# Two attentions in a loop: rope on one engine, and filling products dealt out anew around the turned maxima

### What does this kernel compute?

```python
def apply_rope(x):                       # q and k of the self attention
    even, odd = (x[..., 0::2], x[..., 1::2])
    rot = jnp.stack((even * cos - odd * sin, even * sin + odd * cos), axis=-1)
    return rot.reshape(x.shape)

q, k, v = jnp.split(x @ qkv_w.T + qkv_b, 3, axis=-1)     # then split in heads
q, k = (apply_rope(q), apply_rope(k))
tokens = tokens + merge_heads(masked_attn(q, k, v, valid)) @ out_w.T + out_b
query, src = rmsnorm(tokens, sq_norm_w), rmsnorm(seq_tokens, s_norm_w)
...                                      # cq from query, ck and cv from src
attended = merge_heads(masked_attn(cq, ck, cv, svalid)) @ mha_out_w.T + mha_out_b
update = attended * valid_rows
gate = jax.nn.sigmoid(jnp.concatenate([tokens, update], axis=-1) @ gate_w.T + gate_b)
tokens = tokens + gate * update
h = rmsnorm(tokens, ffn_norm_w)
g, val = jnp.split(h @ gu_w.T + gu_b, 2, axis=-1)
return tokens + jax.nn.silu(g) * val @ down_w.T + down_b
```

### Which lines change?

Rope is now done by VectorE alone: GpSimd's products with the sine (`sines`) are gone, and the helper `rope` becomes `rope_products` and `rope_sum`, which VectorE runs at other places among its maxima. On TensorE, four filling products that were split two and two around the turned maxima are split three and one, and in three places one of the three is done between the values and the second pair's scores. The source's keys and values are computed as four products of 256 columns where they were two of 512. One `kv_out` and one `weigh` move on VectorE.

```diff
-                def sines(m):
-                    for t in range(NT):
-                        pool.wait_ge(qk_ok, at(m, 2, t + 1))
-                        turned(nc.gpsimd, t, 0).then_inc(rsin_ok, 1)
...
                     mean_to_rstd(b + 1, 0)
-                    sines(b + 1)
                     key_biases(b + 1)
...
-                def gate_up(b, m, bank, parts=(0, 1)):
+                def gate_up(b, m, bank, steps=range(4)):
+                    for step in steps:
+                        part, kt = divmod(step, NT)
...
-                def keys_and_values(n, tt, kts):
-                    return project(KV_BANKS[tt], 0, tt, srcT, w_min, L, 2 * L, kts)
+                def keys_and_values(n, tt, steps):
+                    for step in steps:
+                        part, kt = divmod(step, NT)
+                        m = project(KV_BANKS[tt], part * L, tt, srcT, w_min, (1 + part) * L, L, (kt,))
+                    return m
...
# TensorE, self attention
-                                keys_and_values(n, 0, (0,))
+                                keys_and_values(n, 0, (0, 1))
                         if (where, g) == ("turned", 0) and tail:
-                            keys_and_values(n, 0, (1,)).then_inc(kv_ps, 1)
+                            keys_and_values(n, 0, (2,))
...
                         if (where, g) == ("first pair", 0) and tail:
                             pe.wait_ge(upd_ok, at(b, 2, 2))
                             turn(FILL, upd, updT_ps)
+                            keys_and_values(n, 0, (3,)).then_inc(kv_ps, 1)
                         if (where, g) == ("second pair", 0) and tail:
                             pe.wait_ge(updT_ok, b + 1)
-                            gate(b, 0, (0, 1))
+                            gate(b, 0, (0, 1, 2))
                         if (where, g) == ("turned", 1) and tail:
-                            gate(b, 0, (2, 3))
+                            gate(b, 0, (3,))
                         if (where, g) == ("second pair", 1) and tail:
-                            gate(b, 1, (0, 1))
+                            gate(b, 1, (1, 2))
+                        if (where, g) == ("first pair", 1) and tail:
+                            gate(b, 1, (0,))
                         if (where, g) == ("turned", 2) and tail:
-                            gate(b, 1, (2, 3)).then_inc(gate_ps, 1)
+                            gate(b, 1, (3,)).then_inc(gate_ps, 1)
                         if (where, g) == ("second pair", 2) and tail:
                             pe.wait_ge(z_ok, at(b, 2, 2))
-                            keys_and_values(n, 1, (0,))
+                            keys_and_values(n, 1, (0, 1, 2))
                         if (where, g) == ("turned", 3) and tail:
-                            keys_and_values(n, 1, (1,)).then_inc(kv_ps, 1)
+                            keys_and_values(n, 1, (3,)).then_inc(kv_ps, 1)
...
# TensorE, cross attention
+                        if where == "first pair" and g in (1, 2) and rest:
+                            pe.wait_ge(hid_ok, at(f, MT, 5 + g))
+                            gate_up(f, 5 + g, GU_BANKS[5 + g], steps=(0,))
                         if where == "second pair" and g < 3 and rest:
                             if g == 0 and ahead:
                                 pe.wait_ge(v_ok, n + 1)
-                            pe.wait_ge(hid_ok, at(f, MT, 5 + g))
-                            gate_up(f, 5 + g, GU_BANKS[5 + g], parts=(0,))
+                                pe.wait_ge(hid_ok, at(f, MT, 5))
+                            gate_up(f, 5 + g, GU_BANKS[5 + g], steps=(0, 1, 2) if g == 0 else (1, 2))
                         if where == "turned" and g >= 1 and rest:
-                            gate_up(f, 4 + g, GU_BANKS[4 + g], parts=(1,))
+                            gate_up(f, 4 + g, GU_BANKS[4 + g], steps=(3,))
...
# VectorE
-                def rope(m, tt):
+                def rope_products(m, tt):
                     dve.wait_ge(qk_ok, at(m, 2, tt + 1))
-                    turned(nc.vector, tt, 1)
-                    nc.vector.tensor_tensor(QKc[:, tt, :], QK[:, tt, :], rope_cos[:, tt, :], ALU.mult).then_inc(rcos_ok, 1)
-                    dve.wait_ge(rcos_ok, at(m, 2, tt + 1))
-                    dve.wait_ge(rsin_ok, at(m, 2, tt + 1))
+                    for e in range(2):
+                        turned(nc.vector, tt, e)
+                    nc.vector.tensor_tensor(QKc[:, tt, :], QK[:, tt, :], rope_cos[:, tt, :], ALU.mult).then_inc(rope_ok, 1)
+
+                def rope_sum(m, tt):
+                    dve.wait_ge(rope_ok, at(m, 2, tt + 1))
                     nc.vector.tensor_tensor(QS[:, tt, :, 0:HD], ..., ALU.add).then_inc(qp_ok, 1)
...
# VectorE, self attention
                     update(b)
+                    gain(n + 2)
+                    maxima(n, 0, 1, 0)
                     kv_out(n, 0)
-                    gain(n + 2)
-                    for half in range(2):
-                        maxima(n, 0, 1, half)
+                    maxima(n, 0, 1, 1)
...
                     weigh(n + 1, 5)
-                    weigh(n + 1, 6)
                     clear(0)
                     divide(n, 0, 3)
+                    weigh(n + 1, 6)
...
# VectorE, cross attention
                     qk_add(n, 0)
+                    rope_products(n, 0)
                     qk_add(n, 1)
-                    rope(n, 0)
                     maxima(b, 1, 1, 0)
+                    rope_sum(n, 0)
                     add_v(n)
                     maxima(b, 1, 1, 1)
-                    rope(n, 1)
+                    rope_products(n, 1)
+                    rope_sum(n, 1)
```

More of the change, by code:

```diff
@@ L810, in build @@
             X1_ok, X1T_ps, X1T_ok = sem2("X1_ok"), sem2("X1T_ps"), sem2("X1T_ok")
-            qkv_ps, qk_ok, v_ok, rsin_ok, rcos_ok, qp_ok = (sem2(n) for n in
-                ("qkv_ps", "qk_ok", "v_ok", "rsin_ok", "rcos_ok", "qp_ok"))
+            qkv_ps, qk_ok, v_ok, rope_ok, qp_ok = (sem2(n) for n in
+                ("qkv_ps", "qk_ok", "v_ok", "rope_ok", "qp_ok"))
             QKT_ps, QKT_ok = sem2("QKT_ps"), sem2("QKT_ok")
@@ L994, in _ @@
                 mean_to_rstd(0, 1)
-                pool.wait_ge(rope_in, 32)
-                sines(0)
                 pool.wait_ge(qp_ok, 2)
@@ L1312, in turn_values @@
                     m.then_inc(Og_ps, 1)
-                def gate_up(b, m, bank, parts=(0, 1)):
[L1316 to L1323, removed]
+                def gate_up(b, m, bank, steps=range(4)):
+                    for step in steps:
+                        part, kt = divmod(step, NT)
+                        if m == 0 and step == 0:
+                            pe.wait_ge(X3T_ok, b + 1)
+                        c0 = part * HID + m * P
+                        i_ = nc.tensor.matmul(ps[bank][:, part * C:(part + 1) * C], w_gu[:, kt, c0:c0 + P],
+                                              X3T[:, kt, :], start=(kt == 0), stop=(kt == 1))
+                    if 3 in steps:
                         i_.then_inc(gu_ps, 1)
@@ L1473, in last_fill @@
                             pe.wait_ge(hid_ok, at(f, MT, 6 + g))
-                            gate_up(f, 6 + g, GU_BANKS[6 + g], parts=(0,))
+                            gate_up(f, 6 + g, GU_BANKS[6 + g], steps=(0, 1, 2))
                         if where == "turned" and g in (1, 2):
-                            gate_up(f, 5 + g, GU_BANKS[5 + g], parts=(1,))
+                            gate_up(f, 5 + g, GU_BANKS[5 + g], steps=(3,))
                         if (where, g) == ("turned", 3):
@@ L1522, in _ @@
                 for tt in range(NT):
-                    keys_and_values(0, tt, (0, 1)).then_inc(kv_ps, 1)
+                    keys_and_values(0, tt, range(4)).then_inc(kv_ps, 1)
                 pe.wait_ge(X1_ok, 1)
@@ L1926, in _ @@
                     qk_add(0, tt)
-                    rope(0, tt)
+                    rope_products(0, tt)
+                    rope_sum(0, tt)
                 add_v(0)
```

### What does the profiler show before the change?

The page is one execution under the profiler, slowest core; times in us unless marked ns, Lnnn a source line. Parts: engine busy times, 40 slices in busy tenths (PEclk is TensorE's granted clock), DMA queues, the critical chain, the costliest instruction groups (busy, mean ns, idle before and its releaser), DMA issues.

```text
span 1709.7 us, 33668 instructions
## 1 busy us (share of the span) xinstructions
PE 1570.0 (92%) x11982; PEld 1065.6 (62%) x11982; DVE 1186.0 (69%) x2823; ACT 853.8 (50%) x1596; POOL 307.5 (18%) x492
## 2 busy tenths in 40 slices
PE   6899995778999999999999999999999999999998
PEld 5666662345666666666666666666666666666666
DVE  2599996557767676767676767676767676767653
ACT  4588883334545454545454545454545454545452
POOL 4366662010101010102020202020202020202010
PEclk9999997689999999999999999999999999999999
DMA  6344443011010101010101010101010101010100
GB/s 205 132 172 177 179 172 142 26 34 50 8 59 6 58 7 58 6 58 6 58 6 58 6 58 6 58 6 57 7 54 11 50 14 48 16 47 17 46 13 13
DMA packets 39713, 94.33 MB, mean 55 GB/s; under 512 B 4928, under 2 KB 20704, under 8 KB 39424
## 3 DMA queue, kind: packets, MB, share of 16 engines
q1 hardware_dynamic: 36496, 85.95, 14.4%
q0 software_dynamic: 2176, 7.22, 1.2%
q10 hardware_dynamic: 1008, 0.73, 0.1%
HBM read 56.14 MB, written 37.75 MB: 55 GB/s over the span
## 4 chain that ended last, share of the span: by engine, by line
PE 50%; issue 13%; DVE 12%; ACT 8%; POOL 1%; ACTq 0%; DVEq 0%; POOLq 0%
PE bank L1246 11%; PE bank L1321 10%; PE bank L1226 9%; ACT Pt L1049 6%; PE bank L1332 5%; PE bank L1241 3%; DVE QS L1688 3%; DVE QX L1688 3%; PE bank L1269 3%; PE bank L1301 2%; PE bank L1340 2%; PE bank L1235 1%; PE bank L1219 1%; DVE QKc L1655 1%; PE bank L1310 1%
## 5 line engine op out<-in xcount | busy, mean ns | idle before, releaser
L1049 ACT ACTIVATE Pt<-bank 128x1024 f32<-128x1024 f32 x256 | 262.2, 1024 | 247.4 <-PE bank L1246 247.4
L1246 PE MATMUL bank<-QKT 32*128 32x256 f32 x2048 | 296.5, 407 | 24.3 <-ACT Pt L1049 10.1
L1241 PE MATMUL bank<-QKT 32*128 32x256 f32 x2048 | 275.2, 406 | 2.6 <-ACT QKT L1037 2.6
L1246 PEld LDWEIGHTS bank<-QKT 32*128 32x128 f32 x2048 | 178.2, 187 | 150.8 <-ACT Pt L1049 72.8
L1321 PE MATMUL bank<-X3T,w_gu 128*128 128x256 f32 x1024 | 250.9, 384 | 12.3 <-DVE VP L1664 11.6
L1321 PEld LDWEIGHTS bank<-X3T,w_gu 128*128 128x128 f32 x1024 | 186.1, 191 | 40.6 <-DVE VP L1664 17.2
L1688 DVE TENSOR_REDUCE QS<-bank 128x4 f32<-128x1024 f32 x128 | 155.1, 1222 | 57.7 <-PE bank L1241 57.7
L1688 DVE TENSOR_REDUCE QX<-bank 128x4 f32<-128x1024 f32 x128 | 153.3, 1218 | 40.2 <-PE bank L1241 40.2
L1241 PEld LDWEIGHTS bank<-QKT 32*128 32x128 f32 x2048 | 167.9, 187 | 16.9 <-issue 10.4
L960 POOL TENSOR_TENSOR rstd<-mse,mhalf 128x1 f32<-128x1 f32 x32 | 18.9, 607 | 876.0 <-DVE mse L1751 876.0
L1042 ACT ACTIVATE QKT<-bank 128x256 f32<-128x256 f32 x128 | 49.2, 384 | 245.8 <-PE bank L1269 245.8
(11 more groups left out here) (274 smaller groups left out, 2652.0 us busy)
## 6 DMA issues: line engine op xcount, KB each, us to landing
o<-stored SPq DMA_DIRECT2D x68, 512.0 KB, 3.2
stored<-o SPq DMA_DIRECT2D x64, 512.0 KB, 2.6
src<-in_fside SPq DMA_DIRECT2D x17, 256.0 KB, 2.7
X<-in_x SPq DMA_DIRECT2D x16, 256.0 KB, 6.6
out_dram<-res SPq DMA_DIRECT2D x15, 256.0 KB, 2.2
qrow<-in_cond SPq DMA_DIRECT2D x17, 128.0 KB, 3.3
w_gu<-in_gu_wT POOLq DMA_DIRECT2D x1, 2048.0 KB, 12.3
w_down<-in_down_wT POOLq DMA_DIRECT2D x1, 1024.0 KB, 14.3
```

Source lines behind the costliest of these rows:

```text
L1049: nc.scalar.activation(Pt[:, g % 2, 2 * pair:2 * pair + 2].rearrange("p j t c -> p (j t c)"), psum[:, 4 * 512:6 * 512], ACT.Exp).then_inc( ...
L1241: return nc.tensor.matmul(ps[j][:, qt * C:(qt + 1) * C], QKT[j * HP:(j + 1) * HP, g, qt * P:(qt + 1) * P], QKT[j * HP:(j + 1) * HP, g, C:2 ...
L1246: return nc.tensor.matmul(ps[4 + j % 2][:, kt * C:(kt + 1) * C], QKT[j * HP:(j + 1) * HP, g, C + kt * P:C + (kt + 1) * P], QKT[j * HP:(j + ...
```

### What were the times without the change?

| | before |
|---|---|
| time, median of 3 runs (range) | 1721.77 us (1721.62 to 1724.51) |
| the profiled execution: own time, span | 1711.56 us, 1709.7 us |
| busy: TensorE (PE) / VectorE (DVE) / ScalarE (ACT) / GpSimd (POOL) | 92% / 69% / 50% / 18% |
| chain that ended last: PE / issue / DVE / ACT / POOL | 50% / 13% / 12% / 8% / 1% |
| exponent (L1049), 256 times, mean of one | 1024 ns |
| maxima (L1688), 128 times each for QS and QX, mean of one | 1222 ns, 1218 ns |
| granted TensorE clock, mean | 0.981 |

### Faster or slower?

Faster: a run takes 1.7% less time than it did.

The kernel takes 1693.39 us (median of 4 runs, 1690.13 to 1697.5), where it took 1721.80 us: ratio 0.9833, 95% interval 0.9808 to 0.9857. The forecast was 1694 us, in a range from 1681 to 1711.

A forecast was written before the change was run, and what follows sets the result against it. TensorE was taken to bound the loop. Self attention 0.6 to 0.9 us plus cross attention about 1.0 was summed as 1.6 to 2.2 us a unit; near 14.5 units gave 24 to 32, taken as 28: 1694 us, range 1681 to 1711.

The forecast's parts named there:

- all 28 us into units: Whole loop: 1.6 to 2.2 us saved a unit, near 14.5 units, 24 to 32 us, taken as 28.
- One product fewer behind the turned maxima: Attention rounds on TensorE: scores start sooner after ScalarE's copy, 0.34 us off each of seven rounds in a unit.
- the product taken away goes free behind the first pair: First self round: a gap of 0.53 us takes the moved product at no cost.
- a third product behind the second pair sticks out by 0.12 us: First self round: 0.31 us was idle at the second pair, so 0.12 us of the added product lengthens the round.
- Each of the three products moved between the values and the second pair's scores: Behind 1.07 us of values the exponent leaves about 0.1, so each product gives back some 0.33 us, all it won.
- A third product behind the second pair's scores, beside the turned values of the round before: TensorE's fill beside turned values: a third product there sticks out by about 0.3 us.
- Self attention nets 0.6 to 0.9 us: Self attention rounds of a unit: gains less products that stick out, about 0.6 to 0.9 us net.
- The cross attention nets about 1.0 us: Cross attention: last maxima of the first round start 0.65 us sooner, plus one round's 0.34 not given back.
- The rival, that VectorE is late for the hidden units: Added rope delays hidden units for the moved gate product: 0.5 us in two cross rounds, about 1730 us; slower: chance 0.08.

### Why the prediction came out right

**The main cause.** A loop unit, the work on one sequence, lost 1.48 us, from 85.83 to 84.35, by two things that work together. First, with one filling product fewer behind the turned maxima the scores start sooner: in the second self round 0.14 us after ScalarE's copy, where it had been 0.38. Second, with rope on VectorE alone and its sum put behind the maxima, VectorE's cosine product takes 0.68 us, where it had taken 1.34 beside GpSimd's sine product, and TensorE no longer waits 0.83 us for VectorE in the first cross round. With rope alone changed and the old fill, a unit lost 0.57 us and the kernel took 1707.14 us. With the new fill alone (and the operations of VectorE that moved in the self attention), rope as before, a unit lost 0.69 us and the kernel took 1711.10 us. The remaining 0.22 us comes only with both: with rope as before, three filling products in the first cross round waited 0.83 us for VectorE and made that round 7.54 us, while with rope early they fitted in and it took 6.70.

**Where the gain of 28.4 us lies.** A second profile of the kernel before, with a span of 1722.6 us, which is near its median, can be set against that of the kernel after, 1695.3 us. Of the 27.3 us between them, 19.2 are in the 13 whole loop units (1115.79 against 1096.58), 5.9 lie before them and 2.1 behind (rounded). The forecast put all 28 us into units: 1.6 to 2.2 us each, 14.5 times. Its own terms, 0.6 to 0.9 us in the self attention and 1.0 in the cross attention, add up to 1.6 to 1.9 only, so that 28 us was the top of its sum. A unit really gave 1.48 us; 14.5 times that is 21.5 us, and the kernel would have taken 1700 us. The mechanism was right; that 1694 and 1693.39 lie so close is luck, because a start that took less time made up for the rest, and that part was not forecast.

**Step by step.**

- *One product fewer behind the turned maxima takes 0.34 us off a round.* Right in kind, somewhat large: rounds that lost only this product went from 6.01 to 5.76 us (0.25) and from 20.40 to 20.08 (0.32). The forecast allowed 0.04 us from the end of ScalarE's copy to the scores; it was 0.14 us in the second self round and 0.05 in the third. Why the two differ is not shown.
- *In the first self round the product taken away goes free behind the first pair, and a third product behind the second pair sticks out by 0.12 us.* Nothing stuck out: the round went from 6.00 to 5.68, and its maxima still end 0.05 us before the next turn, as they did before the change. The idle time of 0.31 us in front of the turn understated the room.
- *Each of the three products moved between the values and the second pair's scores sticks out by 0.33 us.* This term was mis-sized: it was 0.45 us, the whole product, in the second self and the second cross round. With the three taken out again, both went from 6.21 to 5.76 us. In the third cross round the same step did not help (6.14 to 6.25 us): TensorE waited 0.37 us there for VectorE's maxima, as it had before the change (0.38), so the price of the move is not shown in that round. The forecast counted 0.1 us between the end of the values, which the profile models and does not measure, and the scores as room; none of it could be used.
- *A third product behind the second pair's scores, beside the turned values of the round before, sticks out by 0.3 us.* Mis-sized the other way: 0.13 us. In the third self round the turn now starts 0.18 us after its maxima end, where 0.05 is usual; and with three products there in the second rounds these took 5.89 us, against 5.76 with two.
- *Self attention nets 0.6 to 0.9 us.* Right: 0.68 (0.32 - 0.20 + 0.19 + 0.37).
- *The cross attention nets about 1.0 us, of which 0.65 in the first round.* Measured 0.80, of which 0.58 in the first round: its last reduction of maxima starts 5.42 us after the first turn (1036.55 to 1041.97), where it had been 6.01 (1041.08 to 1047.09). Its cause was right and has two parts: with GpSimd's products gone but VectorE's old order the round took 6.95 us, so 0.33 us is GpSimd's absence and the other 0.26 the sum put behind the maxima. The cosine product fell from 1.34 to 0.68 us, and 0.68 is also what the second one of the kernel before took, when GpSimd was idle. The page GPSIMD Engine Reference of the Trainium skill ("Specifications") says that GpSimd's SBUF interfaces are shared with VectorE, with contention where a VectorE instruction has two inputs in SBUF; the cosine product is one, and the trace agrees.
- *The rival, that VectorE is late for the hidden units (inner columns of the feed-forward layer) the moved product waits for, which would give about 1730 us.* It did not happen: in the second cross round the hidden unit was ready at 1046.05, and the product started at 1046.31, straight behind the values. Nor does 1730 us come out of its terms: 0.5 us in two rounds and 0.33 in three are 2.0 us a unit, 29 us in 14.5 units, which added to 1694 gives 1723 us. The distance from values to scores was 1.63 us there and in the self attention alike, where no such wait exists. These are the hidden unit and the product:

```profile
1045.57 0.48 DVE L1714 SCALAR_TENSOR_TENSOR hid<-bank,b_gu,th 128x256 f32<-128x256 f32 x1
...
1046.31 0.70 PE L1311 MATMUL bank<-X3T,w_gu 128*128 128x256 f32 x2
```

**What the change gave away.** The product before the second pair's scores was its weak place. With the three products behind those scores instead, three there and one behind the turned maxima, a unit took 83.26 us and the kernel 1680.29 us, 13 us less than the changed kernel. With two behind those scores and two behind the turned maxima again it took 1691.89 us and a unit 84.20: what the move had won behind the turned maxima, up to 0.32 us a round, it had lost before the scores, and a little more.

**What stays open.** Why the start took less time is not shown. The rest that 14.5 units do not explain goes with rope: it is 5.7 to 7.8 us of the measured time in the five kernels with rope on VectorE alone, and 2.1 us in the one with rope as before and the new fill, though each of these times is known to some 4 us only. From the first load of the source, near 290 us, to the first one of the loop it took 153.0, 159.6 and 159.2 us in the three profiles with GpSimd's sine products, and 148.7 to 153.3 us in the five without. In the windows from 330 to 350 us the first three have a granted clock of 0.57 to 0.64, the other five 0.74 to 0.95; but the 0.57 belongs to the 153.0 us, so that window alone does not explain it. No run took the products out of the start alone. Nor did a run separate the operations of VectorE that moved in the self attention, or the splitting of the products of keys and values, from the rest of the new fill.

### What carries over to other kernels?

Fill belongs in a wait that another engine sets and that is longer than the fill; measure each such window by the distance between the instructions around it, in a run with one product more or fewer, and not by the idle time or the modelled ends that a timeline shows. Before an elementwise product is given to GpSimd, look at what VectorE does beside it: the help here cost VectorE 0.66 us in a product of 0.68 us. And when a gain is to be put down to a loop, time the loop by a row that recurs, and take the start apart from it.

### What did the runs show of the hardware?

GpSimd was slower beside VectorE too, in some of its copies. The copies of the key biases into the queries' and keys' tile of the self attention (QS) and into the keys' tile of the cross attention (KX), 128 by 16 elements each, are the same instructions in both kernels. These are their rows in the kernel before (shortest, median, longest in ns):

```profile
L944 POOL COPY QS<-keybias x24: 669/672/692, 529.0 to 1474.0; 128x16 f32 x24
L944 POOL COPY KX<-keybias x24: 206/207/213, 529.6 to 1474.6; 128x16 f32 x24
```

and in the kernel after, where they run earlier:

```profile
L944 POOL COPY QS<-keybias x24: 211/212/215, 529.9 to 1458.0; 128x16 f32 x24
L944 POOL COPY KX<-keybias x24: 212/213/216, 530.0 to 1458.2; 128x16 f32 x24
```

The same copy into QS took 672 ns and then 212; the copy into KX took 207 and 213. In the kernel before, these rows of GpSimd and VectorE stand side by side in one unit:

```profile
1043.29 1.34 DVE L1655 TENSOR_TENSOR QKc<-QK,rope_cos 128x512 f32<-128x512 f32 x1
...
1044.02 0.69 POOL L944 COPY QS<-keybias 128x16 f32 x1
1044.64 0.21 POOL L944 COPY KX<-keybias 128x16 f32 x1
1044.67 0.70 DVE L1658 TENSOR_TENSOR QS<-QKc,QKr 128x512 f32<-128x512 f32 x1
1044.77 0.67 POOL L944 COPY QS<-keybias 128x16 f32 x1
```

A copy that started while VectorE's cosine product or sum was running ended only 0.07 to 0.08 us after that instruction. The copy into KX, which started between the two, took 0.21 us.

The mean granted clock of a whole execution differed between runs of the same kernel, 0.970 to 0.981 for the kernel before, and its span with it, 1725.6 to 1709.7 us, while its loop unit stayed at 85.83 us in both profiles.
